# The first loads of a four-layer conditional kernel: ids read in one go, loads issued in another order

**Profile.** How to read it: one execution, slowest core, us unless ns; L and a number is a source line. 1 busy time by engine, 2 the same in 40 slices (tenths; PEclk the granted TensorE clock), 3 DMA queues, 4 the chain that set the end, 5 groups by cost and what they waited for, 6 DMA issues and landing times.

```text
span 101.8 us, 1998 instructions
## 1 busy us (share of the span) xinstructions
PE 85.2 (84%) x468; PEld 69.9 (69%) x468; DVE 79.3 (78%) x317; ACT 37.5 (37%) x111; POOL 36.9 (36%) x58
## 2 busy tenths in 40 slices
PE   4939929999999999989996999899879747986940
PEld 3627629986877889878875898787668624864620
DVE  0003745449799999999999999999999899498980
ACT  0500342304531456247504763455346523901400
POOL 7220010000240030773193309713921392288570
PEclk9999995569999999999999999999999999999998
DMA  2583443352623764088606850884356018602014
GB/s 47 119 302 100 103 103 103 103 181 77 170 59 94 221 226 121 0 232 267 184 19 238 245 168 12 282 255 125 92 177 195 0 77 241 177 21 110 0 52 155
DMA packets 7642, 13.88 MB, mean 136 GB/s; under 512 B 1106, under 2 KB 1746, under 8 KB 7634
## 3 DMA queue, kind: packets, MB, share of 16 engines
q1 hardware_dynamic: 6048, 11.56, 37.7%
q10 hardware_dynamic: 1586, 2.23, 7.0%
HBM read 11.69 MB, written 2.10 MB: 135 GB/s over the span
## 4 chain that ended last, share of the span: by engine, by line
DVE 38%; PE 33%; SPq 10%; issue 9%; DMA 3%; POOL 2%; ACT 1%; POOLq 1%; DVEq 1%
SPq L286 8%; DVE x_fm L653 6%; PE ps_du L459 5%; PE ps_t L402 5%; DVE x3bu L669 4%; DVE dkey L603 4%; PE ps_pl L437 4%; PE ps_l L383 3%; DVE x_fm L661 3%; DVE nmasked L609 3%; PE ps_x L393 3%; DMA w_third<-w_dram 3%; DVE y_tm L677 2%; DVE nbmax_o L600 2%; PE ps_x L469 2%
## 5 line engine op out<-in xcount | busy, mean ns | idle before, releaser
L1010 POOL TENSOR_TENSOR scaled<-n_tm,rows_sb 128x512 f32<-128x512 f32 x6 | 7.6, 1271 | 19.9 <-ACT n_tm L894 19.9
L383 PE MATMUL ps_l<-x_fm,w_sb 128*128 128x256 f32 x44 | 11.4, 383 | 1.8 <-DMA w_sb<-w_dram 1.7
L459 PE MATMUL ps_du<-x_fm,w_sb 128*128 128x256 f32 x32 | 9.1, 404 | 4.2 <-DVE x_fm L661 4.2
L568 DVE SCALAR_TENSOR_TENSOR x_fm<-ps_l,w_sb,x_fm 128x256 f32<-128x256 f32 x11 | 5.2, 475 | 8.3 <-PE ps_l L383 8.3
L997 POOL TENSOR_TENSOR rstd<-veps,half_neg 128x2 f32<-128x2 f32 x8 | 5.8, 724 | 15.6 <-DVE veps L695 15.5
L991 POOL COPY mask_b<-masks 128x132 f32 x8 | 2.4, 296 | 21.9 <-DVE nmax L609 18.3
L383 PEld LDWEIGHTS ps_l<-x_fm,w_sb 128*128 128x128 f32 x44 | 7.9, 190 | 3.5 <-issue 2.7
L448 PE MATMUL ps_pl<-x_fm,w_sb 128*128 128x256 f32 x32 | 9.7, 386 | 0.1
L1004 POOL TENSOR_TENSOR x3b<-x_tm,rows_sb 128x512 f32<-128x512 f32 x7 | 8.9, 1272 | 2.0 <-ACT x_tm L887 2.0
L448 PE MATMUL ps_x<-x_fm,w_sb 128*128 128x256 f32 x32 | 9.5, 379 | 0.0
L459 PEld LDWEIGHTS ps_du<-x_fm,w_sb 128*128 128x128 f32 x32 | 5.2, 188 | 5.8 <-issue 3.4
(11 more groups left out here) (111 smaller groups left out, 206.0 us busy)
## 6 DMA issues: line engine op xcount, KB each, us to landing
w_sb<-w_dram SPq DMA_DIRECT2D x15, 257.0 KB, 3.1
rows_sb<-rows_dram SPq DMA_DIRECT2D x7, 384.0 KB, 3.7
w_sb<-w_dram SPq DMA_DIRECT2D x8, 256.5 KB, 3.0
x_fm<-xT_dram ACTq DMA_DIRECT2D x7, 256.0 KB, 3.4
out_dram<-out_tm SPq DMA_DIRECT2D x6, 256.0 KB, 3.3
out_dram<-out_tm SPq DMA_DIRECT2D x4, 128.0 KB, 1.8
rows_last<-rows_dram SPq DMA_DIRECT2D x1, 384.0 KB, 4.6
w_third<-w_dram SPq DMA_DIRECT2D x1, 257.0 KB, 2.6
```

What stands on the lines that cost most here:

```text
L383: mm = nc.tensor.matmul(banks[m], w0b[:, k * DIM + m * P:k * DIM + (m + 1) * P], x0[:, k, :], start=(k == 0), stop=(k == CH - 1))
L459: mm = nc.tensor.matmul(down, w3_sb[p][:, k * BOT:(k + 1) * BOT], x3_fm[p][:, k, :], start=(k == 0), stop=(k == CH - 1))
L1010: nc.gpsimd.tensor_tensor(scaled[p][:, :, :], n_tm[p][:, :, :], row_of(rows_sb[p], G), ALU.mult).then_inc(scaled_ready, 1)
```

**Old kernel.**

| | us |
|---|---|
| median of 3 runs (lowest, highest) | 102.54 (102.04, 103.14) |
| span of the profiled execution | 101.8 |
| TensorE matmul busy, share of the span | 85.2 (84%) |
| VectorE busy | 79.3 (78%) |
| ScalarE busy | 37.5 (37%) |
| GpSimd busy | 36.9 (36%) |
| chain that ended last: VectorE, TensorE, SyncE's queue | 38%, 33%, 10% |
| SyncE issues: w0 of batches 0, 1, 2 | 3.06, 6.63, 11.95 |
| SyncE issues: w2 of batches 0 and 1 | 9.31, 14.57 |
| SyncE issues: w3 and row vectors of batch 0 | 17.17, 19.85 |

**Task.**

```python
def reference(x, id0, id1, id2, id3, ...):          # x: (8, 256, 256) float32
    # layer 0: one of 64 weight matrices for each sequence
    x = x + einsum('bsd,bdh->bsh', x, W0[id0]) + b0[id0][:, None]
    # layer 1: scores from a small tanh layer, one of three masks, softmax, pooling
    scores = einsum('bsa,a->bs', tanh(x @ W1 + b1), v)
    mask = where(id1 == 0, l <= j, where(id1 == 1, l >= j, l != j))
    p = softmax(where(mask, scores[:, None, :], -1e30))
    x = x + einsum('bjl,bld->bjd', p, x) / mask.sum(-1)[..., None]
    # layer 2: one of 8 weight matrices
    x = x + einsum('bnh,boh->bno', x, W2[id2]) + b2[id2][:, None]
    # layer 3: bottleneck of 128 and layer norm, one of 8 (the id comes from 0 to 6)
    z = relu(x @ Wd[id3] + bd[id3])
    return x + layernorm(x + z @ Wu[id3] + bu[id3]) * g[id3] + b[id3]
```

**Patch.** The head of SyncE's program is rewritten. Four ids of layer 0 are read from device memory with one call, and the three w0 loads of the head follow one another. Then SyncE waits for the copy of the ids, reads two ids of layer 2 and one of layer 3 from SBUF, and issues w2 of batch 0, w3 of batch 0, w2 of batch 1 and the row vectors of batch 0. The steps after the head are unchanged.

```diff
+            def rows_of(table, field, n, count):
+
+                _, values = nc.values_load_multi_w_load_instructions(table[0:1, field * BATCHES:field * BATCHES + count],
+                                                                     engines=(mybir.EngineType.SP,), min_val=0, max_val=n - 1)
+                return values
+
             b0, b1_, b2 = HEAD
-            load_w0(b0, early=True)
-            load_w0(b1_, early=True)
-            load_w2(b0, early=True)
+            first_w0 = rows_of(ids, 0, w0.shape[0], 4)
+            for X in HEAD:
+                x0, w0b, x0_loaded, w0_loaded, count = l0_operands(X)
+                sp.dma_start(w0b[:, :], w0[bass.ds(first_w0[X[0]], 1), :, :].rearrange("o p n -> (o p) n")).then_inc(w0_loaded, 16)
             sp.wait_ge(ids_in, 16)
-            load_w0(b2, early=True)
-            load_w2(b1_, early=True)
-            load_w3(b0, early=True)
-            load_rows(b0, early=True)
+            first_w2 = rows_of(ids_sb, 2, w2.shape[0], 2)
+            first_w3 = rows_of(ids_sb, 3, w3.shape[0], 1)
+            sp.dma_start(w2_sb[0][:, :], w2[bass.ds(first_w2[0], 1), :, :].rearrange("o p n -> (o p) n")).then_inc(w2_in[0], 16)
+            sp.dma_start(w3_sb[0][:, :], w3[bass.ds(first_w3[0], 1), :, :].rearrange("o p n -> (o p) n")).then_inc(w3_in[0], 16)
+            sp.dma_start(w2_sb[1][:, :], w2[bass.ds(first_w2[1], 1), :, :].rearrange("o p n -> (o p) n")).then_inc(w2_in[1], 16)
+            sp.dma_start(rows_sb[0][:, :], rows[bass.ds(first_w3[0], 1), :].to_broadcast([P, ROWS_COLS])).then_inc(rows_in[0], 16)
```

**Outcome.** The edit cost 1.1% of the run time.

| | before | after |
|---|---|---|
| median of 20 runs (lowest, highest), us | 102.06 (100.75, 104.05) | 102.74 (101.83, 104.11) |
| ratio after : before, 95% interval | | 1.0111 (1.0075 to 1.0148) |
| span of the profiled execution, us | 101.8 | 101.0 |

The changed kernel is 1.1% slower, about 1.1 us. The ratio leaves out the executions in the machine's slower state, which the medians hold, so it is not the medians' quotient. The two profiled spans point the other way, and that is the first thing to notice: the span of the first trace of before is not a usual one. After's profiled execution took 102.73 us as the time of a run is measured, 1.7 us more than its span; before's median less 1.7 us would be a span of about 100.4, not 101.8. That execution would have been one of about 103.5 us, which only one of before's 20 exceeds.

The account below looks back on a forecast made before the run. SyncE's one-at-a-time id reads and loads were taken to pace the first 20 us, with TensorE and VectorE full behind 25 us. -1.9 + 0.5 - 2.2 = -3.6 us gave 98.9 us, range 97.3 to 101.4.

Parts of the forecast that it names:

- third load's gap: TensorE's 1.9 us wait for the third w0 goes, as its load is issued near 4.5 us instead of 11.95: -1.9 us.
- later first load: Reading four ids instead of one puts register work ahead of the first w0, on the path: +0.5 us.
- clock that stays up: Granted clock stays at 1.00 in the stretch from 17 us, so doubled score-layer and first-layer matmuls and work beside them gain: -2.2 us.
- One reading beside it: In the first 20 us SyncE reads an id, waits, then issues one load, about 2.6 us apart.
- unlikely other side: First w0 shares transfers, lands 2 us later, clock drops earlier: 103.8 us; chance of over 1% slower 0.04.
- a fall ahead of the first layer: Milder form of the other side: only the clock falls after the first gap, about 101 us; no chance of its own.

**Why the prediction was wrong.**

The prediction was 98.9 us, a sum of three terms from 102.54: -1.9 for the third load's gap, +0.5 for a later first load, -2.2 for a clock that stays up. The measured median is 102.74; the ratio to before is 1.0111, 1.1% slower. The step that failed is the clock: there was no usual spell at half speed to win back, and the first layer ran at half speed where that counts. The term for the first load was mis-sized besides.

**The main cause.** Reading four ids ahead of the first load made that load late, and behind the standstill the first layer ran at TensorE's half clock (granted 0.50 from 8.0 to 11.4 us), in a place where nothing hides it any more. In the changed kernel the first layer starts at 8.35 us instead of 6.90, its 128x256 matmuls take 634 ns each instead of 379, and the row sums of batch 0 start at 17.20 us instead of 16.28 and 16.10 in two traces of before: 0.9 to 1.1 us, about what was measured. With ten warm-up matmuls instead of four, so that TensorE had no gap there and the first layer ran at the full clock, the changed kernel took 0.9889 (0.9801 to 0.9977) of the time before, instead of 1.0111. With the first id read alone and its load issued at once, so that the first layer started at 6.93 us and at the full clock, it took 0.9769 (0.9679 to 0.9858), and in a second series 0.9853 (0.9743 to 0.9962).

**The gap of the third load, -1.9 us: right.** TensorE no longer waits for the third w0, and with the first load early the row sums came at 14.29 us against 16.28, 2.0 us sooner. One reading beside it was off: SyncE's loads went out about 2.6 us apart only from the second on, the first two 3.57 us apart (3.06 and 6.63).

**The first load, +0.5 us: mis-sized, 1.45.** The prediction counted some register work, without a row behind the figure. It was 0.77 us (issue at 3.83 against 3.06), nearly all of it the range check of the ids: without the check the load went out at 2.77. About 0.7 us more came from the transfer, which took 4.38 us from issue to landing instead of 3.7. The prediction had named the two other w0 loads beside it as the cause of its unlikely other side (2 us later, 103.8 us). The runs don't show that they are: the same load took 3.5 to 4.4 us in seven traces without them and 3.9 to 4.4 in four with them. The Trainium skill, "DMA: Bandwidth & Descriptors", section "Issuing engines are not separate DMA queues", says that transfers started by different engines run on the same 16 DMA engines and interleave. The traces here don't settle what that costs: the third input load, from ScalarE's queue, landed in 5.6 us in the kernel without the check and in 4.3 in the changed kernel, with the w0 loads beside it in both; in the kernel before it took 4.3, 4.1 and, with its gaps filled, 5.0.

**The clock, -2.2 us: this step failed.** The prediction counted on winning back the half clock from 15.5 to 22.3 us that its one trace of before showed, as if every execution had it. In that execution the size was about right: from the row sums to the next mark on VectorE 11.48 us passed, against 8.92 without such a spell, 2.6 us. But a second trace of the same kernel has no such spell, and filling both of its gaps with unused matmuls, which also left none, kept its time at 1.0002 (0.9967 to 1.0037). There was no 2.2 us to win in a usual execution. The Trainium skill, "TensorE: Matmul & The Clock Gate", section "What's actually happening", says that the throttled state is the default, that activity releases it, and that the same kernel can behave differently from run to run. The traces agree: the same first layer of the same kernel took 379 ns a matmul in one execution of before and 634 in the next.

**And the clock's cost went the other way.** The prediction priced a fall ahead of the first layer as the loss of its gain, about 101 us. But the kernel before is protected against just that, in the one trace that shows it: when its first layer ran at half speed, its third load was still issued at 11.82 us and the wait for it shrank from 1.94 to 0.52 us. Taking SyncE's pace away also took away that slack. Now the half clock counts in full: from the first layer to the row sums 8.85 us pass against 7.36 with the first id read alone, 1.5 us. Over all variants of the changed kernel it is 7.29 to 7.60 us in five traces at the full clock and 8.85 to 9.55 in three at half. By the ratios with four and with ten warm-ups (1.0111 and 0.9889) it is about 2.2% of the time, with an interval from some 1.3 to 3.1% by the second ratio's.

So at the row sums: -2.0 for the gap, +1.45 for the late load, +1.5 for the clock, +0.95 us together. That this meets the 0.92 us seen there is no proof, since the terms come from the same traces. Apart from them, ten warm-ups in place of four, with the load issued as late, brought the row sums from 17.20 to 15.85 us; and at the full clock a first layer started 1.37 us later brought them 1.30 us later.

**What stays open.** How often TensorE is at half speed in the first layer of each kernel isn't known, since only the traced executions show it; one trace of the changed kernel has it, and its 20 times, none under 101.8 us, fit with it being the rule. Nor is it shown that the length of the standstill decides. With four warm-ups the first layer ran at half speed behind waits of 1.4, 2.1, 2.6 and 3.4 us and at full speed behind 1.7, 1.7 and 1.9. Only in the changed kernel, at 3.4 us, did the granted clock fall within the wait; in the other three no fall is recorded in the head, and TensorE seems to have been at half speed from the warm-up on. More warm-up matmuls fill the wait and lengthen the warm-up at once, so the runs don't part the two. With the first id alone the ten executions run from 98.99 to 102.09; what the long ones lost isn't shown, and a fall of the clock near 83 us, which comes and goes in all these kernels and costs about 1 us, is part of such scatter.

**What to carry to other kernels.**

When reads are batched to save round trips, keep the first one, on which the first transfer waits, out of the batch. Look at what a slow pacer hides before it is removed: here, in the trace that shows it, it hid a half clock in the first layer. A spell at half clock in a single trace is a fact of that execution; a second trace, or a run with unused matmuls in the gap, shows whether the usual time hangs on it.

**What the runs showed of the hardware.**

The granted clock in the profile reads 1.00 from the start of the span up to its first recorded fall, also where TensorE runs at half speed. In the second trace of before it is 1.00 at 7 to 9 us, yet the tile's row (ns min/median/max) gives

```profile
L383 PE MATMUL ps_l<-x_fm,w_sb x4: 634/634/767, 6.6 to 8.0; 128*128 128x256 f32 x4
```

In the first trace the same row has 379/379/455, and the warm-up matmuls have 634 as median in both. In the head the duration of a known shape decides, not the column.

A range check of one id on SyncE takes about 0.25 us (steps at 2.60, 2.91, 3.17 and 3.42 us in the changed kernel), and all four were done ahead of the first load, which went out 1.06 us earlier without them.
